# Scores of two cross-attention layers as one plain 32-bit product in place of three reduced-precision ones

## Chip, cores and metric

One Trainium2 chip, 8 cores, one program on all of them. Each core computes 128 rows of the output (half of one of four batches), and no data passes between cores. The metric is the time of one execution in microseconds, taken on the slowest core.

## The reference

Input: `x` (4, 256, 256), context `ctx` (4, 256, 256), a mask, and weights. A block with two cross-attention layers and an MLP comes first, then a grouped-query attention. The change touches only the scores of the two cross-attention layers (16 heads of 128):

```
for each of 2 layers:
    h  = layer_norm(x)
    qh = (h @ wq + bq)   -> 16 heads of 128
    kh = (ctx @ wk + bk) -> 16 heads of 128, and one learned key appended (257 keys)
    vh = (ctx @ wv + bv) -> the same, and one learned value appended
    logits  = qh . kh / sqrt(128)
    weights = softmax(logits)
    x = x + (weights @ vh) @ wo + bo
x = x + gelu(layer_norm(x) @ w_fc1 + b_fc1) @ w_fc2 + b_fc2
then: grouped attention over ctx (32 query heads of 8, 8 key heads), residual, layer norm
```

## The kernel before

Everything of one core stays on chip; only weights stream in. The two layers are cut into 16 groups `G` (8 for each layer) of two heads (`HG = 2`). For each group TensorE computes, in an order written out by hand:

- `query(G + 1)`: the next group's query, plain 32-bit, 4 products of 128 columns;
- `sum_values(G - 1)`: the weighted sum of values of the group before;
- the key and value jobs of later groups (`key_job`, `value_job`, listed by `key_value_jobs`): keys depend on the context alone, so they are computed ahead of their group. In layer 0 there are two jobs in each group, in layer 1 one;
- `turn_probs(G)`: transposes of the normalized probabilities into `PTb`;
- `scores(G + 1)`: into the two banks `Sb`;
- `output(G - 1)`: the output projection, accumulated in `Wb`.

Many products are computed in three parts (`three`): both factors are split into a high part, rounded to the reduced 32-bit type `fp32r`, and a low part, the rest; the product is low x high + high x low + high x high. Lines 1050 to 1052 of the rows are these three. ScalarE makes the high parts (`key_hi` line 573, `query_hi` line 610, `output_hi` line 622, weights `wkvh` line 594, `woh` line 600), VectorE most low parts (`key_lo` line 802, `query_lo` line 809, `output_lo` line 818, `wol` line 825), and GpSimd the low parts of the key and value weights (`wkvl` line 425). Projections of layer inputs (`query`, `sum_values`, and the last group's output, line 1160) are plain 32-bit products; each of those stands in the trace as two matmul rows, so its counts are doubled.

Keys of eight groups lie in a ring, `keys_hi` and `keys_lo`, 258 words a head (256 keys, the learned key, and a copy of it that makes the count even). GpSimd writes the learned keys (`learned_keys`, lines 434 and 436). Scores go on to VectorE (`row_max`, line 784), ScalarE (`exps`, line 631, into `prob`), VectorE (`normalize`), TensorE (transposes, line 1131), ScalarE (`turned_out`, line 639, into `PT`) and TensorE (weighted sum into `Ob`, line 1145).

Each engine works its own list in order, and a semaphore wait holds all that is queued behind it. On ScalarE the order of a group is `exps(G)`, `query_hi(G + 1)`, `output_hi(G - 1)`, output weights, `key_hi`, key and value weights, `turned_out(G)`. On VectorE it is `row_max(G)`, `normalize(G)`, `query_lo(G + 1)`, `output_lo(G - 1)`, then values, output weights and `key_lo` in an order that differs by group. All weight loads are issued from SyncE's queue; a slot is loaded again when its low part has been made. Between the layers (group 7) no next query can be computed, since it needs the new `x`; three more key jobs and three value jobs stand there.

Of the kernel before, what the change touches and what calls it, by code (L numbers as in the profile page):

```python
# [19 lines left out]
P = 128  # L20
# [88 lines left out]
def build(nc, first_d, wkv_d, wq_d, wo_d, rows_d, mask_d, w1_d, w2_d, gw_d, gmask_d, out_d):  # L109
    with ExitStack() as es:  # L110
        def sb(name, shape, dt=F32):
            return es.enter_context(nc.sbuf_tensor(name, shape, dt))
# [34 lines left out]
        keys_hi, keys_lo = sb("keys_hi", [P, RING * HG, TP], F32R), sb("keys_lo", [P, RING * HG, TP], F32R)  # L147
# [3 lines left out]
        Qh, Ql = sbs("Qh", 2, [P, HG, Q], F32R), sbs("Ql", 2, [P, HG, Q], F32R)  # L151
# [68 lines left out]
        k_done, v_done, k_hi, k_lo, v_out = sem("k_done"), sem("v_done"), sem("k_hi"), sem("k_lo"), sem("v_out")  # L220
        lk_hi = sem("lk_hi")
# [4 lines left out]
        q_done, q_hi, q_lo, scored, max_done = (sem(n) for n in ("q_done", "q_hi", "q_lo", "scored", "max_done"))  # L226
# [168 lines left out]
        def _(pool):  # L395
# [170 lines left out]
        def _(act):  # L566
            def key_hi(J):
                act.wait_ge(k_done, J + 1)

                if J >= RING:  # L570
                    act.wait_ge(scored, J - RING + 1)
                i = J % RING * HG
                act.activation(keys_hi[:, i:i + HG, 0:S], Kb[:, :, :], ACT.Copy).then_inc(k_hi, 1)  # L573

# [28 lines left out]
            def query_hi(G):  # L603
# [45 lines left out]
            key_hi(0)  # L649
# [3 lines left out]
            query_hi(0)  # L653
            value_weights_hi(1)
            key_hi(1)
# [8 lines left out]
            for G in range(GROUPS):  # L664
                mid, before, late, turning, last = key_value_jobs(G)
                exps(G)
                if G % NG < NG - 1:
                    query_hi(G + 1)
# [7 lines left out]
                for kind, J in mid:  # L676
                    if kind == "K":
                        key_hi(J)
# [12 lines left out]
                if G == NG - 1:  # L691
                    output_hi(G)
                if G == NG - 1:
                    weights_hi(LATE_SPLITS[0])
                    key_hi(9)
                    key_hi(10)
                    h_turned(1, NCOL + C_LS, NCOL + C_LO)
                    weights_hi(LATE_SPLITS[1])
                    key_hi(11)
                    query_hi(NG)  # L700
# [68 lines left out]
        def _(dve):  # L769
# [35 lines left out]
            def query_lo(G):  # L805
                layer, g = divmod(G, NG)
                dve.wait_ge(q_hi, G + 1)
                for h in range(HG):
                    ins = dve.scalar_tensor_tensor(
                        out=Ql[G % 2][:, h, :], in0=Qb[:, h * Q:(h + 1) * Q], scalar=col(layer, g * HG + h),  # L810
                        in1=Qh[G % 2][:, h, :].bitcast(F32), op0=ALU.add, op1=ALU.subtract)
                ins.then_inc(q_lo, 1)
# [51 lines left out]
            key_lo(0)  # L864
# [9 lines left out]
            query_lo(0)  # L874
            value_out(0)
            key_lo(1)
# [7 lines left out]
            for G in range(GROUPS):  # L884
# [8 lines left out]
                if G % NG < NG - 1:  # L893
                    query_lo(G + 1)
# [3 lines left out]
                for kind, J in mid:  # L898
                    if kind == early:
                        (key_lo if kind == "K" else value_out)(J)  # L900
# [4 lines left out]
                for kind, J in mid:  # L905
                    if kind == after:
                        (key_lo if kind == "K" else value_out)(J)
                if G == 0:
                    output_weights_lo(G)
                if G % NG == NG - 1:  # L910
# [7 lines left out]
                    for kind, J in before:  # L918
                        (key_lo if kind == "K" else value_out)(J)
# [7 lines left out]
                    for kind, J in late[:1]:  # L927
                        (key_lo if kind == "K" else value_out)(J)
                    normal(n)
                    for kind, J in late[1:]:  # L930
                        (key_lo if kind == "K" else value_out)(J)
# [4 lines left out]
                if G == NG - 1:  # L936
                    for kind, J in turning:
                        (key_lo if kind == "K" else value_out)(J)
                    query_lo(NG)
                    for kind, J in last:  # L940
                        (key_lo if kind == "K" else value_out)(J)
# [105 lines left out]
        def _(pe):  # L1047
# [21 lines left out]
            def key_job(J):  # L1069
# [7 lines left out]
                pe.wait_ge(k_lo, J)  # L1077
# [21 lines left out]
            def query(G):  # L1099
                pe.wait_ge(wq_in[G % RAW_QO], (G // RAW_QO + 1) * 16)  # L1100

                if G >= 1:
                    pe.wait_ge(q_lo, G)
# [8 lines left out]
            def scores(G):  # L1112
                pe.wait_ge(q_lo, G + 1)
                pe.wait_ge(k_lo, G + 1)
# [19 lines left out]
            def sum_values(G):  # L1134
# [5 lines left out]
                if G == LAST:  # L1140
                    pe.wait_ge(q_lo, GROUPS)
# [35 lines left out]
            def turn_grouped_keys(n):  # L1177

                if n == 0:
                    pe.wait_ge(kx_ready, TC * REP)  # L1180
                    pe.wait_ge(k_lo, GROUPS)
# [22 lines left out]
            for G in range(GROUPS):  # L1204
# [27 lines left out]
                if G == NG - 1:  # L1232

                    pe.wait_ge(q_lo, NG)
# [231 lines left out]
```

## Time and profile before

| | |
|---|---|
| timed runs | 157.99, 175.1, 174.6 us; median 174.6 |
| the profiled execution | 157.81 us, span of its slowest core 155.9 us |
| spans of the 8 cores | 155.4 to 155.9 us, granted TensorE clock 0.994 to 1.000 |
| busy time in the span | TensorE 147.7, weight loads 136.9, ScalarE 105.7, VectorE 104.1, GpSimd 88.6 us |
| moved from HBM | 25.05 MB |
| groups of layer 0 | first scores at 12.8 us, a steady group 6.5 us |
| groups of layer 1 | scores of group 8 at 73.9 us, a steady group 5.1 us |
| MLP and grouped attention | from 116 us to the end |

The span goes from the first to the last instruction of a core. A matmul's row lasts longer than its slot, since the next one starts while it drains; to read what TensorE's work costs, take distances of starts. A row of several like instructions (x8) gives the time from the first's start to the last's end.

### The profile page before, as it was taken

Reading aid. Unit: us, or ns where it says so; the run is one execution under the profiler, and the core shown is the slowest. Engines: PE = TensorE matmul, PEld = TensorE weight load, DVE = VectorE, ACT = ScalarE, POOL = GpSimd, SP = SyncE. Lnnn points to the kernel's source line nnn. Section 1 sums busy time; section 2 is a strip of 40 time slices with the busy share of each in tenths; the row PEclk is TensorE's granted clock in tenths of the full one; section 3 lists DMA queues with packets and bytes.
Section 4 is the critical chain, followed back from the end, with each engine's and each line's share of the span. In section 5 each row is a group of like instructions: output and inputs, shape, how many; then the busy total and the mean of one; then the engine's idle time right before and its main releaser. Section 6 shows DMA issues by size and latency. Waiting matters only on the chain.

```text
span 155.9 us, 3643 instructions; the slowest of 8 cores (155.4 to 155.9 us)
## 1 busy us (share of the span) xinstructions
PE 147.7 (95%) x1248; PEld 136.9 (88%) x1248; DVE 104.1 (67%) x330; ACT 105.7 (68%) x280; POOL 88.6 (57%) x97
## 2 busy tenths in 40 slices
PE   6799999999999999999999999999999999699990
PEld 5489999999999989999999999999998998477650
DVE  0278878977858767475689877887733018999943
ACT  3146966786595968526594978677428857999950
POOL 4046655272552828956249575990006999999300
PEclk9999999999999999999999999999999999999998
DMA  5999999999783759971995343189200000000000
GB/s 146 218 294 326 342 335 344 321 344 229 244 271 118 289 183 267 275 249 26 197 310 139 117 139 105 37 211 282 111 4 0 0 0 2 2 4 0 4 0 34
DMA packets 8946, 25.42 MB, mean 163 GB/s; under 512 B 1120, under 2 KB 1376, under 8 KB 8672
## 3 DMA queue, kind: packets, MB, share of 16 engines
q1 hardware_dynamic: 8928, 25.19, 53.3%
q8 instruction: 10, 0.16, 0.4%
q14 instruction: 8, 0.07, 0.1%
HBM read 25.05 MB, written 0.13 MB: 162 GB/s over the span
## 4 chain that ended last, share of the span: by engine, by line
PE 79%; DVE 10%; DMA 4%; issue 3%; ACT 2%; SPq 1%; DVEq 0%; ACTq 0%
PE Ob L1145 9%; PE Qb L1108 9%; DVE wqo_ring L968 6%; PE Kb L1050 5%; PE Kb L1051 5%; PE Kb L1052 5%; PE PTb L1131 4%; PE Vb L1050 4%; PE Vb L1052 4%; PE Vb L1051 4%; DMA wkv_ring<-wkv_dram 4%; PE Sb L1050 3%; PE Sb L1051 2%; PE Sb L1052 2%; PE Wb L1050 2%
## 5 line engine op out<-in xcount | busy, mean ns | idle before, releaser
L425 POOL TENSOR_TENSOR wkvl<-wkv_ring,wkvh 128x1024 fp32r<-128x1024 f32 (+1 forms) x15 | 33.1, 2206 | 35.5 <-ACT wkvh L594 32.3
L631 ACT ACTIVATE prob<-Sb,nmax 128x257 f32<-128x257 f32 x32 | 15.0, 474 | 12.9 <-DVE nmax L784 12.9
L573 ACT ACTIVATE keys_hi<-Kb 128x512 fp32r<-128x512 f32 x16 | 9.7, 606 | 14.2 <-PE Kb L1052 11.6
L1050 PE MATMUL Vb<-wkvh,cTl 128*128 128x256 f32 x60 | 17.9, 299 | 0.0
L1050 PE MATMUL Kb<-cTh,wkvl 128*128 128x256 f32 x60 | 17.4, 290 | 0.0
L1145 PE MATMUL Ob<-PT,values 128*128 128x128 f32 x124 | 16.8, 278 | 0.4 <-ACT PT L639 0.3
L1108 PE MATMUL Qb<-hT,wqo_ring 128*128 128x128 f32 x128 | 16.9, 275 | 0.0
L1051 PE MATMUL Kb<-cTl,wkvh 128*128 128x256 f32 x60 | 16.9, 281 | 0.0
L1052 PE MATMUL Kb<-cTh,wkvh 128*128 128x256 f32 x60 | 16.8, 281 | 0.0
L1051 PE MATMUL Vb<-wkvl,cTh 128*128 128x256 f32 x60 | 16.8, 280 | 0.0
L1052 PE MATMUL Vb<-wkvh,cTh 128*128 128x256 f32 x60 | 16.8, 280 | 0.0
L1145 PEld LDWEIGHTS Ob<-PT,values 128*128 128x128 f32 x124 | 15.1, 192 | 0.9 <-ACT PT L639 0.8
L1108 PEld LDWEIGHTS Qb<-hT,wqo_ring 128*128 128x128 f32 x128 | 15.8, 191 | 0.1
L802 DVE TENSOR_TENSOR keys_lo<-Kb,keys_hi 128x512 fp32r<-128x512 f32 x16 | 11.0, 689 | 5.8 <-ACT keys_hi L573 5.8
L417 POOL TENSOR_TENSOR vrow<-wkv_ring 128x256 f32<-128x256 f32 x16 | 12.3, 768 | 2.0 <-DMA wkv_ring<-wkv_dram 2.0
L789 DVE RECIPROCAL rsum<-sums 128x2 f32<-128x2 f32 x16 | 2.7, 166 | 16.0 <-ACT prob L631 16.0
L594 ACT ACTIVATE wkvh<-wkv_ring 128x1024 fp32r<-128x1024 f32 x12 | 12.8, 1063 | 0.0
L784 DVE TENSOR_REDUCE nmax<-Sb 128x1 f32<-128x257 f32 x32 | 12.0, 416 | 0.5 <-PE Sb L1052 0.5
L1050 PEld LDWEIGHTS Kb<-cTh,wkvl 128*128 128x128 f32 x60 | 11.3, 188 | 0.3 <-issue 0.2
L443 POOL TENSOR_TENSOR rstd<-rstd,minus_half 128x1 f32<-128x1 f32 x3 | 2.0, 664 | 16.9 <-DVE rstd L834 16.9
L1050 PEld LDWEIGHTS Vb<-wkvh,cTl 128*128 128x128 f32 x60 | 11.3, 189 | 0.2 <-DVE kvn L882 0.2
L639 ACT ACTIVATE PT<-PTb 128x512 f32<-128x512 f32 x16 | 9.6, 602 | 2.5 <-PE PTb L1131 2.5
(213 smaller groups left out, 457.0 us busy)
## 6 DMA issues: line engine op xcount, KB each, us to landing
wkv_ring<-wkv_dram SPq DMA_DIRECT2D x12, 768.0 KB, 7.1
wqo_ring<-wq_dram SPq DMA_DIRECT2D x16, 256.0 KB, 6.5
wqo_ring<-wo_dram SPq DMA_DIRECT2D x16, 256.0 KB, 6.5
wkv_ring<-w_dram SPq DMA_DIRECT2D x2, 1024.0 KB, 9.5
wkv_ring<-wkv_dram SPq DMA_DIRECT2D x7, 256.0 KB, 7.8
wkv_ring<-wkv_dram SPq DMA_DIRECT2D x2, 512.0 KB, 8.1
rows<-rows_dram SPq DMA_DIRECT2D x1, 704.0 KB, 8.9
gw<-gw_dram SPq DMA_DIRECT2D x1, 640.0 KB, 7.5
```

The source lines that it names most:

```text
L417: pool.tensor_tensor(vrow[J % SPLIT_KV][:, :], raw[:, NKV:NKV + GC], raw[:, NKV + GC:NPKV], ALU.subtract).then_inc(vrow_ready, 1)
L425: pool.tensor_tensor(wkvl[i][:, part], wkv[J % RAW_KV][:, part], wkvh[i][:, part].bitcast(F32), ALU.subtract).then_inc(wkv_lo, 1)
L573: act.activation(keys_hi[:, i:i + HG, 0:S], Kb[:, :, :], ACT.Copy).then_inc(k_hi, 1)
L594: act.activation(wkvh[J % SPLIT_KV][:, :], wkv[J % RAW_KV][:, 0:NKV], ACT.Copy).then_inc(wkv_hi, 1)
L631: act.activation(prob[:, h, :], Sb[h][:, 0:T1], ACT.Exp, bias=nmax[:, h:h + 1], accum_out=sums[:, h:h + 1]).then_inc(exp_done, 1)
L784: ins = dve.tensor_reduce(nmax[:, h:h + 1], Sb[h][:, 0:T1], AX.X, ALU.max, negate=True)
L802: dve.tensor_tensor(keys_lo[:, i:i + HG, 0:S], Kb[:, :, :], keys_hi[:, i:i + HG, 0:S].bitcast(F32), ALU.subtract).then_inc(k_lo, 1)
L1050: pe.matmul(out, w_lo, m_hi, start=first, stop=False)
L1051: pe.matmul(out, w_hi, m_lo, start=False, stop=False)
L1052: return pe.matmul(out, w_hi, m_hi, start=False, stop=final)
L1108: ins = pe.matmul(Qb[:, h * Q:(h + 1) * Q], wk_at(wq[G % RAW_QO], kc, h), hT[:, kc, :], start=(kc == 0), stop=(kc == KC - 1))
L1145: ins = pe.matmul(out, values[:, G % RING, t, h * K:(h + 1) * K], PT[G % 2][:, h, t, :], start=(t == 0), stop=(t == TC - 1))
```

## The change

The scores become one plain 32-bit product for each head. Keys and queries are kept whole: `keys` and `Qs` take the place of four arrays, VectorE copies the keys out of PSUM (`key_out`), and ScalarE's rounding of the keys, VectorE's query subtraction and GpSimd's subtraction of the learned keys are gone. ScalarE's query instruction stays and writes plain 32-bit numbers. The product has 257 columns. Waits on `k_lo` and `q_lo` become waits on `k_out` and `q_out`.

```
-        keys_hi, keys_lo = sb("keys_hi", [P, RING * HG, TP], F32R), sb("keys_lo", [P, RING * HG, TP], F32R)
+        keys = sb("keys", [P, RING * HG, TP])
-        Qh, Ql = sbs("Qh", 2, [P, HG, Q], F32R), sbs("Ql", 2, [P, HG, Q], F32R)
+        Qs = sbs("Qs", 2, [P, HG, Q])
...
 (GpSimd)
-                pool.tensor_copy(keys_hi[:, :, S:TP], col2).then_inc(lk_hi, 1)
-                pool.wait_ge(lk_hi, layer + 1)
-                pool.tensor_tensor(keys_lo[:, :, S:TP], col2, keys_hi[:, :, S:TP].bitcast(F32),
-                                   ALU.subtract).then_inc(lk_ready, 1)
+                pool.tensor_copy(keys[:, :, S:TP], col2).then_inc(lk_ready, 1)
...
 (ScalarE; key_hi and all its calls are removed)
-            def key_hi(J):
-                act.wait_ge(k_done, J + 1)
-                if J >= RING:
-                    act.wait_ge(scored, J - RING + 1)
-                i = J % RING * HG
-                act.activation(keys_hi[:, i:i + HG, 0:S], Kb[:, :, :], ACT.Copy).then_inc(k_hi, 1)
...
-                    ins = act.activation(Qh[G % 2][:, h, :], Qb[:, h * Q:(h + 1) * Q], ACT.Identity,
+                    ins = act.activation(Qs[G % 2][:, h, :], Qb[:, h * Q:(h + 1) * Q], ACT.Identity,
                                          bias=col(layer, g * HG + h))
-                ins.then_inc(q_hi, 1)
+                ins.then_inc(q_out, 1)
...
 (VectorE; query_lo and all its calls are removed, key_out stands wherever key_lo stood)
-            def key_lo(J):
-                dve.wait_ge(k_hi, J + 1)
+            def key_out(J):
+                dve.wait_ge(k_done, J + 1)
+
+                if J >= RING:
+                    dve.wait_ge(scored, J - RING + 1)
                 i = J % RING * HG
-                dve.tensor_tensor(keys_lo[:, i:i + HG, 0:S], Kb[:, :, :], keys_hi[:, i:i + HG, 0:S].bitcast(F32),
-                                  ALU.subtract).then_inc(k_lo, 1)
+                dve.tensor_copy(keys[:, i:i + HG, 0:S], Kb[:, :, :]).then_inc(k_out, 1)
...
 (TensorE)
             def scores(G):
-                pe.wait_ge(q_lo, G + 1)
-                pe.wait_ge(k_lo, G + 1)
+                pe.wait_ge(q_out, G + 1)
+                pe.wait_ge(k_out, G + 1)
                 pe.wait_ge(lk_ready, G // NG + 1)
...
-                    ins = three(Sb[h][:, 0:TP], [q[G % 2][:, h, :] for q in (Qh, Ql)],
-                                [k[:, G % RING * HG + h, :] for k in (keys_hi, keys_lo)], True, True)
+                    ins = pe.matmul(Sb[h][:, 0:T1], Qs[G % 2][:, h, :], keys[:, G % RING * HG + h, 0:T1], start=True,
+                                    stop=True)
                 ins.then_inc(scored, 1)
```

## Rows read from the trace of the kernel before

**Rows 1.** Busy time, share of the span and instructions of each engine (page, part 1).

```profile
PE 147.7 (95%) x1248; PEld 136.9 (88%) x1248; DVE 104.1 (67%) x330; ACT 105.7 (68%) x280; POOL 88.6 (57%) x97
```

**Rows 2.** Windows: length, busy PE, PEld, DVE, ACT, POOL, clock, DMA, GB/s.

```profile
31.80:38.30 6.50, 6.50 (x59) 6.50 (x58) 4.88 (x16) 4.62 (x13) 3.06 (x3) 1.00 1.00 295
```

**Rows 3.** Timeline of TensorE in a steady group: start, duration, line, operation.

```profile
28.36 0.28 PE L1050 MATMUL Kb<-cTh,wkvl 128*128 128x256 f32 x1
...
29.79 0.60 PE L1131 MATMUL PTb<-identity,prob 128*128 128x128 f32 x4
...
30.95 0.28 PE L1050 MATMUL Wb<-woh,Ol 128*128 128x256 f32 x1
```

**Rows 4.** Timeline of TensorE, output of the last group and what follows.

```profile
115.44 1.03 PE L1160 MATMUL Wb<-wqo_ring,Of 128*128 128x256 f32 x4
116.30 0.60 PE L1189 MATMUL Kb<-identity,Kx 128*128 128x128 f32 x4
```

**Rows 5.** Groups by line and shape: busy us, mean ns, idle before.

```profile
L573 ACT ACTIVATE keys_hi<-Kb 128x512 fp32r<-128x512 f32 x16 | 9.7, 606 | 14.2 <-PE Kb L1052 11.6 <-PE Kb L1059 2.6
...
L802 DVE TENSOR_TENSOR keys_lo<-Kb,keys_hi 128x512 fp32r<-128x512 f32 x16 | 11.0, 689 | 5.8 <-ACT keys_hi L573 5.8
...
L978 DVE COPY values<-Wb 128x512 f32<-128x512 f32 x7 | 4.7, 678 | 0.0
...
L809 DVE SCALAR_TENSOR_TENSOR Ql<-Qb,first,Qh 128x128 fp32r<-128x128 f32 x32 | 9.7, 344 | 1.1 <-ACT Qh L610 1.1
...
L436 POOL TENSOR_TENSOR keys_lo<-lk,keys_hi 128x32 fp32r<-128x32 f32 x2 | 0.5, 256 | 0.2
```

**Rows 6.** Timeline, group 1: query subtraction, transposes, first output matmul.

```profile
22.94 0.61 DVE L809 SCALAR_TENSOR_TENSOR Ql<-Qb,first,Qh 128x128 fp32r<-128x128 f32 x2
23.08 0.66 PE L1131 MATMUL PTb<-identity,prob 128*128 128x128 f32 x4
...
24.44 0.28 PE L1050 MATMUL Wb<-woh,Ol 128*128 128x256 f32 x1
```

**Rows 7.** Timeline of ScalarE and TensorE, groups 6 and 7.

```profile
56.01 0.60 ACT L573 ACTIVATE keys_hi<-Kb 128x512 fp32r<-128x512 f32 x1 [1.70 <-PE Kb L1052]
56.16 0.36 PE L1050 MATMUL Sb<-keys_hi,Ql 128*128 128x258 f32 x1
...
57.45 0.59 ACT L639 ACTIVATE PT<-PTb 128x512 f32<-128x512 f32 x1
...
58.09 1.16 PE L1145 MATMUL Ob<-PT,values 128*128 128x128 f32 x8 [0.27 <-ACT PT L639]
...
61.93 1.16 PE L1145 MATMUL Ob<-PT,values 128*128 128x128 f32 x8
```

**Rows 8.** Timeline between the layers: subtraction of keys 10 and key job 11.

```profile
69.14 0.69 DVE L802 TENSOR_TENSOR keys_lo<-Kb,keys_hi 128x512 fp32r<-128x512 f32 x1
...
69.67 0.27 PE L1175 MATMUL Ob<-identity,xn 128*128 128x128 f32 x1
...
69.97 0.35 PE L1050 MATMUL Kb<-cTh,wkvl 128*128 128x256 f32 x1
```

**Rows 9.** Timeline of TensorE around the scores of group 8.

```profile
73.64 0.28 PE L1052 MATMUL Vb<-wkvh,cTh 128*128 128x256 f32 x1
...
74.70 1.05 PE L1108 MATMUL Qb<-hT,wqo_ring 128*128 128x128 f32 x8
```

**Rows 10.** Timeline of TensorE in group 10.

```profile
87.61 0.63 PE L1131 MATMUL PTb<-identity,prob 128*128 128x128 f32 x4
...
88.92 0.28 PE L1050 MATMUL Wb<-woh,Ol 128*128 128x256 f32 x1
```

**Rows 11.** Timeline of TensorE, end of layer 1.

```profile
110.14 1.13 PE L1145 MATMUL Ob<-PT,values 128*128 128x128 f32 x8
...
112.67 0.66 PE L1131 MATMUL PTb<-identity,prob 128*128 128x128 f32 x4
...
114.07 0.65 PE L1145 MATMUL Ob<-PT,values 128*128 128x128 f32 x4
```

More of the change, by code:

```diff
@@ L225, in build @@
         x_new, x_biased_ready = sem("x_new"), sem("x_biased_ready")
-        q_done, q_hi, q_lo, scored, max_done = (sem(n) for n in ("q_done", "q_hi", "q_lo", "scored", "max_done"))
+        q_done, q_out, scored, max_done = (sem(n) for n in ("q_done", "q_out", "scored", "max_done"))
         exp_done, rsum_done, normed = sem("exp_done"), sem("rsum_done"), sem("normed")
@@ L601, in output_weights_hi, with query_out @@
                                ACT.Copy).then_inc(wo_hi, 1)
-            def query_hi(G):
+            def query_out(G):
                 layer, g = divmod(G, NG)
@@ L652, in _ @@
             key_weights_hi(1)
-            query_hi(0)
+            query_out(0)
             value_weights_hi(1)
-            key_hi(1)
             key_weights_hi(2)
@@ L667, in _ @@
                 if G % NG < NG - 1:
-                    query_hi(G + 1)
+                    query_out(G + 1)
                 if G % NG:
@@ L675, in _ @@
                     key_weights_hi(3)
-                for kind, J in mid:
-                    if kind == "K":
-                        key_hi(J)
                 if G == 0:
@@ L797, in normalize @@
                 ins.then_inc(normed, 1)
-            def key_lo(J):
-                dve.wait_ge(k_hi, J + 1)
+            def key_out(J):
+                dve.wait_ge(k_done, J + 1)
+                if J >= RING:
+                    dve.wait_ge(scored, J - RING + 1)
                 i = J % RING * HG
-                dve.tensor_tensor(keys_lo[:, i:i + HG, 0:S], Kb[:, :, :], keys_hi[:, i:i + HG, 0:S].bitcast(F32),
-                                  ALU.subtract).then_inc(k_lo, 1)
[L805 to L812, printed above, removed]
+                dve.tensor_copy(keys[:, i:i + HG, 0:S], Kb[:, :, :]).then_inc(k_out, 1)
             def output_lo(G):
@@ L863, in _ @@
                                   ALU.mult).then_inc(cols_scaled, 1)
-            key_lo(0)
+            key_out(0)
             dve.wait_ge(cols_scaled, LAYERS)
@@ L873, in _ @@
             key_weights_lo(1)
-            query_lo(0)
             value_out(0)
-            key_lo(1)
+            key_out(1)
             def grouped_bias():
@@ L892, in _ @@
                 normalize(G)
-                if G % NG < NG - 1:
-                    query_lo(G + 1)
                 if G % NG:
@@ L899, in _ @@
                     if kind == early:
-                        (key_lo if kind == "K" else value_out)(J)
+                        (key_out if kind == "K" else value_out)(J)
                 if 0 < G < LAST and G != NG:
@@ L906, in _ @@
                     if kind == after:
-                        (key_lo if kind == "K" else value_out)(J)
+                        (key_out if kind == "K" else value_out)(J)
                 if G == 0:
@@ L918, in _ @@
                     for kind, J in before:
-                        (key_lo if kind == "K" else value_out)(J)
+                        (key_out if kind == "K" else value_out)(J)
                     dve.wait_ge(wo_done, G + 1)
@@ L927, in _ @@
                     for kind, J in late[:1]:
-                        (key_lo if kind == "K" else value_out)(J)
+                        (key_out if kind == "K" else value_out)(J)
                     normal(n)
                     for kind, J in late[1:]:
-                        (key_lo if kind == "K" else value_out)(J)
+                        (key_out if kind == "K" else value_out)(J)
                     if G == NG - 1:
@@ L937, in _ @@
                     for kind, J in turning:
-                        (key_lo if kind == "K" else value_out)(J)
-                    query_lo(NG)
+                        (key_out if kind == "K" else value_out)(J)
                     for kind, J in last:
-                        (key_lo if kind == "K" else value_out)(J)
+                        (key_out if kind == "K" else value_out)(J)
             dve.wait_ge(fc2_done, 2)
@@ L1075, in key_job @@
                     pe.wait_ge(wkv_lo, J)
-                pe.wait_ge(k_lo, J)
+                pe.wait_ge(k_out, J)
                 for h in range(HG):
@@ L1102, in query @@
                 if G >= 1:
-                    pe.wait_ge(q_lo, G)
+                    pe.wait_ge(q_out, G)
                 for h in range(HG):
@@ L1140, in sum_values @@
                 if G == LAST:
-                    pe.wait_ge(q_lo, GROUPS)
+                    pe.wait_ge(q_out, GROUPS)
                 for h in range(HG):
@@ L1180, in turn_grouped_keys @@
                     pe.wait_ge(kx_ready, TC * REP)
-                    pe.wait_ge(k_lo, GROUPS)
+                    pe.wait_ge(k_out, GROUPS)
                 elif n == 1:
@@ L1232, in _ @@
                 if G == NG - 1:
-                    pe.wait_ge(q_lo, NG)
+                    pe.wait_ge(q_out, NG)
                     turn_x(1)
```

9 lines of the change are left out of this document (2 added, 7 removed).

## Prediction

> **What bounds the kernel now.** I read the engine totals first. TensorE is busy 95% of the span; the other engines lie between 57% and 68% [rows 1]. A busy matmul row is not proof of a full engine, because matmuls overlap, so I looked next at one steady group of layer 0, 31.80 to 38.30 us. There TensorE is busy for all 6.50 us at a granted clock of 1.00, VectorE for 4.88 and ScalarE for 4.62 [rows 2]. The start-to-start distances then tell the same [rows 3]: the four transposes lie in one row of 0.60 us, and one such matmul lasts 0.27 (the row at 69.67 in rows 8), so they start (0.60 - 0.27) / 3 = 0.11 apart and fill 0.44; the twelve key matmuls start (29.79 - 28.36) / 12 = 0.119 apart; and 0.44 with six score matmuls at 0.12 fills the 1.16 us from 29.79 to 30.95 with nothing left over. So in a steady group every tenth of a microsecond added to TensorE's work is paid in full, and work taken from ScalarE or VectorE returns nothing by itself. It returns something only where TensorE stands still for one of them. Those places are the second thing to find, and because a matmul row lasts 0.28 us while its successor may start after 0.12, a wait of under about 0.15 us leaves no idle time in the rows: it has to be read as a distance that is longer than in a steady group.
>
> **The plain product, the cost.** A group's scores are now six matmuls (three for each of two heads) of 258 columns. They take 1.16 - 0.44 = 0.72 us, 0.120 each [rows 3]. After the change there are two 32-bit products of 257 columns. No row of before shows that product in this place, but the output projection of the last group is the same kind with 256 columns: two products appear as four matmul rows, and the next work starts 0.86 us after the first of them, at 116.30 against 115.44 [rows 4], so 0.215 each and 0.43 for a product. With one column more that is 0.863 us for a group, against 0.72: +0.142 us, and for 16 groups **+2.27 us**. Bounds: each start is read to 0.01 us, so the 0.72 and the 0.86 may each be off by 0.01, and the price is 0.12 to 0.16 a group, 1.9 to 2.5 us. The 257th column is odd, and that is not shown for TensorE; I take the value of rows 4, which is the nearest.
>
> 0.43 us for 256 columns is 3.6 times the 0.119 of one reduced matmul of 256 columns [rows 4, 3]. If it came to four times what a reduced matmul costs, 4 x 0.12 for each head, a group would pay 0.96 us, +0.24, and 16 groups +3.8 us; that is a rival below. The Trainium skill ("FP8 and Floating Point Precision", TensorE Precision Notes) speaks against the change in this way: true FP32 makes four passes through the array, where the kernel now makes three. By that rule the trace agrees in the number of passes, and each is somewhat cheaper than a reduced matmul.
>
> **What leaves ScalarE and VectorE.** ScalarE loses 16 roundings of keys of 0.606 us (9.7 us); its query instructions stay, only their output type differs. VectorE swaps 16 subtractions of 0.689 us for 16 copies of the same 128x512 out of PSUM. Copies of that shape elsewhere take 0.678 [rows 5], so the copy itself saves nothing; it does start up to 0.6 us earlier, because it waits for TensorE's keys and no longer for ScalarE. VectorE also loses 32 query subtractions of 0.344 us, a pair in 0.61 [rows 6]. GpSimd loses two operations of 0.256 us [rows 5]. None of that is a gain while TensorE is full. The new wait of the key copy on VectorE stands ahead of the next group's row maximum; the copy can start when the last key matmul ends, and the scores whose maximum is queued behind it end about 1.1 us after that (0.44 transposes and 0.72, now 0.86, scores [rows 3]), so a 0.69 us copy is over before. Both were true of the subtraction only just: it started 0.6 us later. No DMA is moved. ScalarE reaches the weight rounding of its queue up to 1.5 us earlier, so GpSimd's split and with it the loads on SyncE's queue may be triggered earlier; with TensorE busy for all of a steady group [rows 2] it waits for no load there, so I put that at zero, from -0.3 to +0.3.
>
> **Where TensorE waits today for what is removed.** Six places:
> 1. Group 1. The low part of the query (22.94 to 23.55) is what the scores wait for; from the first transpose to the first output matmul it is 24.44 - 23.08 = 1.36 against 1.16 [rows 6, 3]. The high part, which is all that remains, came from ScalarE far earlier. Gain **0.20**.
> 2. Groups 6 and 7, where there is no next query on TensorE to cover. On ScalarE the rounding of keys starts at 56.01, after the key matmuls; the weight rounding (1.05 us) and the copy of the transposed probabilities (57.45 to 58.04) stand behind it, and the weighted sum starts at 58.09 after 0.27 of idle time [rows 7], 0.43 with the 0.16 by which a row of 0.28 outlasts its slot of 0.12. Without the key rounding the weight rounding can run before, and the copy at about 56.4 to 57.0. So this wait goes. But the next one grows: from the scores of group 7 the chain is maximum 0.75, exponentials 1.0, output part 0.5, rounding of the output weights 0.5, weights 1.05, probabilities 0.60, all on ScalarE after the maximum, and it decides when the next weighted sum starts (61.93 today). It becomes shorter only by the 0.2 us in which ScalarE waited for the late first sum, while TensorE's own score work becomes 0.14 longer. From the scores at 56.16 to 61.93 I find 5.77 - 0.18 = 5.59, so against 5.77 + 0.14 a gain of **0.32**, not 0.43 and more.
> 3. The eleventh key job waits for the subtraction of keys 10 (69.14 to 69.83). It starts at 69.97; unheld it would start at 69.79, 0.12 after the transpose at 69.67 [rows 8]. The copy is no shorter, but GpSimd's queue, which computes the deviation on which VectorE stands before it, is 0.26 shorter. Gain **0.20**.
> 4. The scores of group 8, too, wait for the low part of the query. The last value matmul starts at 73.64, the next query at 74.70 [rows 9]: 1.06, where 0.12 + 0.72 would do, so 0.22. Gain **0.21**.
> 5. Group 10: 88.92 - 87.61 = 1.31 against 1.16 [rows 10, 3]. Gain **0.15**. The other groups of layer 1 show under 0.1 and are not counted.
> 6. The end of layer 1. VectorE's backlog delays the last values and the last maximum; the weighted sum at 110.14 is 0.11 late, the transposes at 112.67 come 2.53 after it (eight sum matmuls at 0.11 and twelve value matmuls at 0.119 fill 2.31), and the last sum 1.40 after those, where 1.15 would do [rows 11]. The first two, 0.33, go with the two query subtractions. Of the last 0.25 only 0.06 goes, since the copy of the probabilities (0.60) still lies between. Gain **0.39**.
>
> The wait of one value job for the biased keys of the last block stays: row maximum, output weights and bias follow the scores as before. At the start nothing changes: the scores of group 0 are reached by TensorE after the low query is there. The tail after 115 us has none of the changed operations.
>
> Sum: 2.27 - (0.20 + 0.32 + 0.20 + 0.21 + 0.15 + 0.39 = 1.47) = +0.80. The profiled execution took 157.81 us, with a span of 155.9 and 1.9 around it, so I predict **158.6 us**, +0.5%. The median shown, 174.6, stands 10.6% above it; the other times are 157.99 and 175.1. The forecast is for an execution like the profiled one and the 157.99. The waits could give 0.9 to 2.0 (reading each to 0.1, six of them), and with the price of 1.9 to 2.5 and 0.3 for the loads the forecast's own range is 157.4 to 159.7.
>
> **Rivals.**
> - *The waits do not come back.* Each is replaced at once by another input that is as late (exponentials for the transposes, the output part for the output). For it: place 2, where that is visible. Against it: in places 1, 4 and 5 the high query is long there. It gives 157.81 + 2.27 = 160.1 us. Chance 0.14.
> - *A head's product costs four reduced matmuls of 0.12*, with the waits gone as forecast: 157.81 + 3.8 - 1.5 = 160.1, the same place. Rows 4 speak against it, with 0.43 in place of 0.48. Chance 0.04. It is the skill's four passes, priced at a reduced one.
> - *The product is much dearer, slower than before.* The rows 4 product has 256 columns and a row of its own; the keys here lie at a step of 258 words, with an odd count. If the second half of each product could not start before the first is done, a half would cost the whole of its row, 1.03 - 3 x 0.215 = 0.385 us [rows 4], in place of 0.215, and 16 groups 64 x 0.17 = 10.9 us more than forecast: 169.5. It is over 2% slower from 0.25 us a half (64 x 0.0365 = 2.3 us more, with the sum's 0.8 above). Nothing in rows 4 hints at it. Chance 0.10 for any price of 0.25 or more.
> - *More is freed than I see.* Short waits under 0.1 in all 16 groups vanish (16 x 0.08 = 1.3), as ScalarE and VectorE stand 10 us freer: 157.3, and with a price at the lower bound 156.9. Against it: rows 3 add up without a rest. Chance 0.10; to be over 2% faster it would have to give 4 us, 0.03.
> - *The change does nothing to TensorE* (a plain product costs what three reduced ones do): 157.81 - 1.47 = 156.3. It would need 0.18 a half, below any row here. Chance 0.04, in the rest below.
>
> **How the numbers follow.** Forecast 0.58, 160.1 0.18, far slower 0.10, faster cases 0.14. The range 156.9 to 160.5 leaves out the far slower case and the ends of the faster ones. Two per cent, 3.2 us, is about what a measurement of this kernel tells from no change: faster 0.04, same 0.86, slower 0.10.
>
> **What the profile after would show.** Score rows of about 0.38 us, four a group, starting 0.215 apart; a steady group of layer 0 of 6.64 us; no idle before the sum of group 6 at about 58.8; two VectorE rows fewer between two maxima, and TensorE at 95% again. I am wrong if the four halves take over 0.9 us, if the transposes-to-output distance of groups 1, 8 or 10 stays 0.15 above that of a steady group, or if ScalarE's weight rounding waits for a load with the probabilities behind it.

## The result and the profile after

The changed kernel takes 158.4 us where the kernel before takes 158.0: the ratio is 1.0025, with a 95% interval of 1.0015 to 1.0035, so +0.4 us. The forecast was +0.8 us. (The median of 174.6 shown for before comes from executions in which some cores ran at a lower clock; both kernels have them, and all times and ratios here leave them out.)

Spans differ among the cores of one execution by up to 0.8 us here, mostly by when the first work of TensorE starts. Therefore I use a second measure for the stages the change touches, called *the layers* below: from the first query product (10.22 us in the core shown before) to the first key transposes of the last block (116.30, [rows 4]), as the mean over the 8 cores of the profiled execution. Before it is 106.06 us, after 106.39: +0.33. The rest after it is 35.43 and 35.44.

The engine totals of after, core 1, answer to [rows 1]: TensorE as before, VectorE 5.3 and ScalarE 7.5 us freer.

```profile
PE 148.0 (95%) x1216; PEld 136.7 (87%) x1216; DVE 98.8 (63%) x298; ACT 98.2 (63%) x264; POOL 89.5 (57%) x95
```

TensorE's timeline in the group that answers to [rows 3], and the next two starts of queries. Columns are start, duration, engine, line, operation. Where a view ended inside a row, as in the two rows of queries here, the row counts only the instructions inside the view (x7, x6 of eight); its start is right.

```profile
30.26 0.60 PE L1100 MATMUL PTb<-identity,prob 128*128 128x128 f32 x4
30.69 1.03 PE L1089 MATMUL Sb<-keys,Qs 128*128 128x257 f32 x4
...
31.38 0.47 PE L1019 MATMUL Wb<-woh,Ol 128*128 128x256 f32 x1
31.68 0.28 PE L1020 MATMUL Wb<-wol,Oh 128*128 128x256 f32 x1
...
32.27 0.94 PE L1077 MATMUL Qb<-hT,wqo_ring 128*128 128x128 f32 x7
...
38.90 0.83 PE L1077 MATMUL Qb<-hT,wqo_ring 128*128 128x128 f32 x6
```

The four halves are one row of 1.03 us, and a half lasts 0.380, so they start (1.03 - 0.38) / 3 = 0.217 apart; the forecast had 0.2158. The first output matmul behind them (0.47) carries the switch; count from one kind of matmul to the same kind. A steady group of layer 0 takes 38.90 - 32.27 = 6.63 us; the forecast had 6.64, before it was 6.50. The mean of the last four steady periods on all eight cores is 6.62, against 6.51 before.

The places answering to [rows 6] to [rows 11], same columns, all of core 1:

```profile
23.62 0.60 PE L1100 MATMUL PTb<-identity,prob 128*128 128x128 f32 x4
...
25.65 1.05 PE L1077 MATMUL Qb<-hT,wqo_ring 128*128 128x128 f32 x8
...
55.16 1.06 ACT L582 ACTIVATE wkvh<-wkv_ring 128x1024 fp32r<-128x1024 f32 x1
56.74 0.60 PE L1100 MATMUL PTb<-identity,prob 128*128 128x128 f32 x4
...
57.18 1.03 PE L1089 MATMUL Sb<-keys,Qs 128*128 128x257 f32 x4
57.38 0.60 ACT L627 ACTIVATE PT<-PTb 128x512 f32<-128x512 f32 x1 [1.16 <-PE PTb L1100]
...
58.77 1.05 PE L1114 MATMUL Ob<-PT,values 128*128 128x128 f32 x8
...
62.65 1.10 PE L1114 MATMUL Ob<-PT,values 128*128 128x128 f32 x8
...
69.59 0.68 DVE L785 COPY keys<-Kb 128x512 f32<-128x512 f32 x1
...
70.32 0.27 PE L1144 MATMUL Ob<-identity,xn 128*128 128x128 f32 x1
70.42 0.36 PE L1019 MATMUL Kb<-cTh,wkvl 128*128 128x256 f32 x1
...
111.09 1.05 PE L1114 MATMUL Ob<-PT,values 128*128 128x128 f32 x8
...
113.40 0.60 PE L1100 MATMUL PTb<-identity,prob 128*128 128x128 f32 x4
...
114.70 0.48 PE L1114 MATMUL Ob<-PT,values 128*128 128x128 f32 x2
```

Group 1 now takes 2.03 us from transposes to query, the same as a steady one (32.27 - 30.26 = 2.01). ScalarE rounds weights 9 at 55.16, ahead of the transposes at 56.74, where before it did so behind them, and the sum of group 6 starts at 58.77 with no idle time; the forecast said about 58.8. The next sum, at 62.65, still ends a chain that is longer than TensorE's own work, as forecast, but a shorter one than forecast: from the scores of group 7 it starts 5.47 us later (62.65 - 57.18), where the forecast had 5.59 and before had 5.77. Key job 11 starts 0.10 after the transpose, where it was 0.30 [rows 8]. At the end, sum to transposes is 2.31 and transposes to sum 1.30, where it was 2.53 and 1.40 [rows 11].

### The profile page after: what moved, and what is told of

It is laid out like the page before. It is cut to its first block, busy times and chain, and to the rows that moved or that the text cites. A ratio compares the mean times of both kernels' runs of the same rounds, so it can differ in the third digit from the quotient of the medians.

```text
span 156.6 us, 3529 instructions; the slowest of 8 cores (155.8 to 156.6 us)
## 1 busy us (share of the span) xinstructions
PE 148.0 (95%) x1216; PEld 136.7 (87%) x1216; DVE 98.8 (63%) x298; ACT 98.2 (63%) x264; POOL 89.5 (57%) x95
## 4 chain that ended last, share of the span: by engine, by line
PE 80%; DVE 11%; DMA 4%; issue 2%; POOL 1%; SPq 0%; DVEq 0%; POOLq 0%
PE Qb L1077 9%; PE Ob L1114 9%; PE Sb L1089 9%; DVE wqo_ring L937 6%; PE Vb L1019 5%; PE Kb L1019 5%; PE PTb L1100 5%; PE Kb L1020 5%; PE Kb L1021 5%; PE Vb L1020 4%; PE Vb L1021 4%; DMA first<-first_dram 4%; PE Wb L1019 3%; PE Wb L1021 2%; PE Wb L1020 2%
## 5 line engine op out<-in xcount | busy, mean ns | idle before, releaser
L424 POOL TENSOR_TENSOR wkvl<-wkv_ring,wkvh 128x1024 fp32r<-128x1024 f32 (+1 forms) x15 | 34.8, 2317 | 34.7 <-ACT wkvh L582 22.8
L1089 PE MATMUL Sb<-keys,Qs 128*128 128x257 f32 x64 | 16.5, 380 | 0.0
L757 DVE TENSOR_TENSOR values<-Vb,vrow 128x512 f32<-128x512 f32 x16 | 11.0, 687 | 3.4 <-PE Vb L1021 1.6
L785 DVE COPY keys<-Kb 128x512 f32<-128x512 f32 x16 | 11.0, 689 | 2.2 <-PE Kb L1021 1.1
L791 DVE SCALAR_TENSOR_TENSOR Ol<-Ob,first,Oh 128x128 fp32r<-128x128 f32 x30 | 9.1, 347 | 4.1 <-ACT Oh L610 4.0
```

The lines of the kernel that those rows point to most:

```text
L424: pool.tensor_tensor(wkvl[i][:, part], wkv[J % RAW_KV][:, part], wkvh[i][:, part].bitcast(F32), ALU.subtract).then_inc(wkv_lo, 1)
L757: dve.tensor_tensor(values[:, J % RING, :, :], Vb[:, :, :], row, ALU.add).then_inc(v_out, 1)
L1089: ins = pe.matmul(Sb[h][:, 0:T1], Qs[G % 2][:, h, :], keys[:, G % RING * HG + h, 0:T1], start=True, stop=True)
```

## Experiments

Each ratio is to the kernel before, run in alternating rounds with it on the same chip. The two sides of the change come first, each alone.

**The relief without the dearer product.** In the changed kernel:

```
-                    ins = pe.matmul(Sb[h][:, 0:T1], Qs[G % 2][:, h, :], keys[:, ..., 0:T1], start=True, stop=True)
+                    ins = three(Sb[h][:, 0:TP], [Qs[G % 2][:, h, :]] * 2, [keys[:, ..., :]] * 2, True, True)
```

(with `keys` and `Qs` in the reduced type, so that the three products can read them)

> The changed kernel with three reduced-precision products of 258 columns again in each head, all three on the same unsplit keys and queries, so TensorE's work is that of before and the work of the other engines is that of after (left out: the low parts of keys and queries, so the scores are only rounded ones). Theory A (the removed work returns the waits at the six places, and only them): the waits of the prediction gave 1.47 us, the trace of after suggests 1.7, so 1.4 to 1.8 us faster than before, ratio about 0.990. Rival (the waits do not come back, and the plain product was simply cheaper than read): ratio 1.000, within 0.3 us. Rival (many small waits come back too): 2.5 us or more, ratio 0.984.

**The dearer product without the relief.** In the kernel before:

```
-                    ins = three(Sb[h][:, 0:TP], [q[G % 2][:, h, :] for q in (Qh, Ql)], ...)
+                    ins = pe.matmul(Sb[h][:, 0:T1], Qh[G % 2][:, h, :].bitcast(F32),
+                                    keys_hi[..., 0:T1].bitcast(F32), start=True, stop=True)
```

> The kernel before with only its score product changed: one plain 32-bit product of 257 columns on the high parts of keys and queries; all low parts are still made and waited for (left out of the result: the low parts in the scores). Theory A as predicted (0.142 us a group): 2.27 us slower than before, ratio 1.0144. Theory B (the price is 0.12 to 0.13 a group, as the periods of the steady groups of after read): 1.9 to 2.1 us slower, ratio 1.012 to 1.013. If the product is cheap and the waits play no part: 0.4 us, ratio 1.0025.

| kernel | ratio, 95% interval | the layers, us | steady group, layer 0 |
|---|---|---|---|
| before | 1 | 106.06 | 6.50 |
| relief_only | 0.9861 (0.9827 to 0.9895) | 104.17 | 6.47 |
| plain_only | 1.0092 (1.0056 to 1.0128) | 107.63 | 6.66 |
| after | 1.0025 (1.0015 to 1.0035) | 106.39 | 6.63 |

The steady groups are read from the starts of two queries in each timeline. First plain_only (core 0), then relief_only (core 0), where the sums of groups 6 and 7 stand too:

```profile
32.13 1.05 PE L1108 MATMUL Qb<-hT,wqo_ring 128*128 128x128 f32 x8
...
38.79 0.94 PE L1108 MATMUL Qb<-hT,wqo_ring 128*128 128x128 f32 x7
```

```profile
31.57 1.05 PE L1077 MATMUL Qb<-hT,wqo_ring 128*128 128x128 f32 x8
...
38.04 1.05 PE L1077 MATMUL Qb<-hT,wqo_ring 128*128 128x128 f32 x8
...
55.61 0.60 PE L1099 MATMUL PTb<-identity,prob 128*128 128x128 f32 x4
...
57.47 1.05 PE L1113 MATMUL Ob<-PT,values 128*128 128x128 f32 x8
```

The relief alone gives 1.89 us in the layers, more than the forecast's 1.47 and a little more than the 1.4 to 1.8 expected. The product, put on top of it, costs 106.39 - 104.17 = 2.22 us, close to the forecast's 2.27. Put into the kernel before, it costs only 1.57, less than the 1.9 to 2.3 expected. Yet a steady group pays the same in both pairs, 0.16 by these two starts, and 0.15 as the mean of four periods on eight cores (6.62 - 6.47 and 6.66 - 6.51); the missing 0.65 went where TensorE waits. Counted from the first query, plain_only (core 0) lags before (core 3) by 0.32 us ahead of group 1 and by 0.21 behind it, by 0.88 at the scores of group 7 and 0.80 at the query of group 8, by 1.69 at the last scores and 1.50 at the end: there TensorE's longer work ran into a wait that it had anyway. So the two parts do not add: they are +1.57 and -1.89, sum -0.32, and together +0.33. Each wait that the relief takes away lays a piece of the price open. The intervals of the ratios in this set are wide, since the executions of before scattered from 158.01 to 159.72; the layers' lengths carry the reading.

**The price by itself.** The changed kernel with each plain product issued twice, and the kernel before with its three products issued twice (`for _ in range(2):` around either).

> The changed kernel with each plain score product issued twice. The price of a pair of plain products by itself: 4 halves of 0.2155, 0.86 us a group, 13.8 us over 16 groups, less what small waits cover (0.3 us): 171.8 us. If a plain product beside reduced ones is really cheaper than read from the last group's output (0.84 a group) it is 13.4. If the halves did not overlap: 24 us.

> The kernel before with the three reduced products of each score issued twice. Their price by itself: 6 x 0.12 = 0.72 us a group, 11.5 us over 16 groups and 0.72 between steady groups; beside the doubled plain product, whose steady groups came out 0.86 longer, this gives the difference of the two products, 0.14 a group. If the reduced products cost 0.74, as the difference of the steady periods of the two kernels (0.12) would have it, 11.8 and 0.74.

Measured: ratios 1.0977 (1.0933 to 1.1020) and 1.0806 (1.0777 to 1.0834). The starts of two neighbouring steady queries, double_plain (core 0), then double_three (core 0):

```profile
49.69 1.05 PE L1077 MATMUL Qb<-hT,wqo_ring 128*128 128x128 f32 x8
...
57.17 1.05 PE L1077 MATMUL Qb<-hT,wqo_ring 128*128 128x128 f32 x8
```

```profile
48.98 1.05 PE L1108 MATMUL Qb<-hT,wqo_ring 128*128 128x128 f32 x8
...
56.22 1.06 PE L1108 MATMUL Qb<-hT,wqo_ring 128*128 128x128 f32 x8
```

7.48 - 6.63 = 0.85 us for the pair of plain products and 7.24 - 6.50 = 0.74 for the six reduced ones: 0.11, where the steady periods above gave 0.16 and the forecast had 0.142. Single periods, read to 0.01 us at each start and differing a little from group to group, do not carry this difference. The mean of four periods on all eight cores does: 7.49 - 6.62 = 0.87 and 7.23 - 6.51 = 0.72, so 0.15, the same as the steady groups of relief_only, plain_only, before and after give.

The layers of the two kernels rose by 15.4 and 12.4 us, more than 16 times these (13.9 and 11.5). The rest comes from one place, group 9. Core 0 of double_three:

```profile
86.27 2.35 POOL L425 TENSOR_TENSOR wkvl<-wkv_ring,wkvh 128x1024 fp32r<-128x1024 f32 x1 [5.73 <-ACT wkvh L594]
86.76 2.41 DVE L825 TENSOR_TENSOR wol<-wqo_ring,woh 128x512 fp32r<-128x512 f32 x1
...
89.56 0.39 PE L1050 MATMUL Vb<-wkvh,cTl 128*128 128x256 f32 x1 [1.72 <-DVE kvn L882]
```

Here VectorE's subtraction of the output weights, which takes 0.68 us alone, starts while GpSimd splits weights, takes 2.41 us, and TensorE idles 1.72 us for what is queued behind it. In double_plain it takes 2.10 us and TensorE idles 1.42. The next experiments meet the same two instructions.

**Is 257 an odd count?** The changed kernel with `0:TP` (258) in place of `0:T1` (257).

> The changed kernel with 258 columns, an even count, in the plain score product. If an odd count costs TensorE nothing, 64 halves with one column more take 64 x 0.0008 = 0.05 us more: same as the changed kernel, ratio to before 1.002 to 1.003, a half 0.216. If odd were slow, it is faster than the changed kernel by 0.3 us or more.

Ratio 1.0038 (1.0025 to 1.0052), layers 106.60; a half lasts 0.381 against 0.380. An even count gains nothing. It may cost 0.2 us; the intervals overlap.

**Which removed work returns which wait?** First the kernel before without the queries' low part (`query_lo` and its calls removed, `[Qh, Qh]` in the three products):

> The kernel before without the low part of the queries: VectorE's query subtraction is gone, TensorE runs the same three reduced products with the high part in its place (left out: the queries' low part). Theory A (the removal of the query subtraction returns the waits of group 1, of the scores of group 8, of groups 10 and 11 and of the end of layer 1; the removal of the key rounding returns groups 6 and 7 and key job 11): about 0.25 + 0.2 + 0.25 + 0.4 = 1.1 us faster over the layers, ratio 0.993, and the idle time before the weighted sum of group 6 and the wait of key job 11 stay. Rival (VectorE's whole backlog matters, of which the key subtraction is the half): 0.5 us or less.

Ratio 0.9940 (0.9924 to 0.9957), 0.76 us in the layers, less than the 1.1 expected: on core 0 the places of the query's low part came back, but the end of layer 1 gave 0.17 in place of 0.4. Groups 6 and 7 are as before: the weighted sum waits 0.26 us for the probabilities, like [rows 7]. Core 0 of no_query_low:

```profile
57.66 1.16 PE L1141 MATMUL Ob<-PT,values 128*128 128x128 f32 x8 [0.26 <-ACT PT L639]
```

Then without the keys' split (`key_hi` and its calls removed, the copy in place of `key_lo`, `[keys_hi, keys_hi]` in the products):

> The kernel before without the split of the keys: VectorE copies them, ScalarE's rounding is gone, TensorE runs the same three reduced products with the copied keys in place of the low part; the queries stay split (left out: the keys' low part). relief_only gave 1.89 us in the layers and no_query_low 0.76; if the two parts add, 1.1 us here, ratio 0.993. By places: groups 6 and 7 0.4, key job 11 0.2, and the rest is what ScalarE and VectorE win by starting earlier, the end of layer 1 above all. If it is 0.6 only, the two parts need each other at the end of layer 1 and at group 1.

This one only takes work away, and it is 10 us slower: ratio 1.0627 (1.0603 to 1.0652). The timelines of VectorE and GpSimd in a steady group show why, core 0 of no_key_split:

```profile
37.86 2.37 POOL L425 TENSOR_TENSOR wkvl<-wkv_ring,wkvh 128x1024 fp32r<-128x1024 f32 x1 [4.31 <-ACT wkvh L591]
37.96 2.82 DVE L815 TENSOR_TENSOR wol<-wqo_ring,woh 128x512 fp32r<-128x512 f32 x1
...
45.67 2.37 POOL L425 TENSOR_TENSOR wkvl<-wkv_ring,wkvh 128x1024 fp32r<-128x1024 f32 x1 [4.30 <-ACT wkvh L591]
45.77 2.81 DVE L815 TENSOR_TENSOR wol<-wqo_ring,woh 128x512 fp32r<-128x512 f32 x1
```

Without the key rounding ScalarE rounds the weights for GpSimd some 2 us earlier against TensorE's work: before, it starts 0.69 us behind the transposes (36.98 against 36.29, core 3), without the key rounding 1.31 ahead of them (34.64 against 35.95, core 0 of nks_wol_first below). GpSimd's split then starts 0.10 us ahead of VectorE's subtraction of the output weights, and that subtraction, 0.68 us alone, ends only 0.55 us after GpSimd's instruction. Copies, maxima and probabilities are queued behind it, and a group takes 7.8 us, 1.3 more than a steady one. Five or six groups of each core have the meeting. To test that and nothing else, the subtraction was moved ahead of the copy of values on VectorE, in this kernel and in the changed one:

```
+                if 0 < G < LAST and G != NG:
+                    output_weights_lo(G)
                 for kind, J in mid:
                     if kind == early:
                         (key_out if kind == "K" else value_out)(J)
-                if 0 < G < LAST and G != NG:
-                    output_weights_lo(G)
```

> no_key_split with one order on VectorE changed: the subtraction of the output weights stands ahead of the copy of values, so it starts some 0.6 us earlier, before GpSimd's split of weights (left out as there: the keys' low part). Theory (the 10 us come from the subtraction waiting for the whole of GpSimd's instruction): no subtraction over 1 us, and the time falls to that of removed key work, ratio 0.990 to 0.995. Rival (something else in the removal of the key rounding costs it, the copies' earlier start or the loads): ratio stays above 1.03.

> The changed kernel with the same order on VectorE. There the subtraction starts 0.15 us ahead of GpSimd's split and holds it (2.74 us in place of 2.37). If this meeting costs the changed kernel nothing on TensorE's path: same as the changed kernel, ratio to before 1.002 to 1.003, with GpSimd's split back at 2.37. If the 0.4 us of GpSimd matter between the layers: 0.2 us less, 1.001.

nks_wol_first, core 0, and its ratio 0.9947 (0.9927 to 0.9968), 0.76 us in the layers:

```profile
35.01 0.68 DVE L815 TENSOR_TENSOR wol<-wqo_ring,woh 128x512 fp32r<-128x512 f32 x1
35.78 2.40 POOL L425 TENSOR_TENSOR wkvl<-wkv_ring,wkvh 128x1024 fp32r<-128x1024 f32 x1 [2.84 <-ACT wkvh L591]
```

The 10 us are gone. The meeting of the two instructions is their cause, shown by one changed order. Not all of the 10 us is the meeting itself: the layers are 6.8 us longer on core 0, which kept its clock. On cores 2, 3, 4, 5 and 7 the granted clock fell as well, to 0.50 (1.2 GHz in place of 2.4) for some microseconds between 66 and 74 us, behind a stretch in which TensorE stood still for most of the time; core 1 stood still about as long and kept 1.00. Core 2:

```profile
66.00:70.00 4.00, 0.71 (x7) 0.51 (x6) 2.87 (x11) 2.43 (x8) 0.85 (x1) 1.00 0.33 86
70.00:74.00 4.00, 4.00 (x22) 3.84 (x21) 1.43 (x3) 1.36 (x3) 3.26 (x3) 0.57 0.88 344
```

(Columns as in [rows 2].) The slowest core sets the time, so this loss is part of it; on cores 4 and 5 the clock was at 0.81 from 132 us on, too, which nothing here explains.

The changed kernel stands at the same edge, on the good side by 0.15 us in groups 2 to 6 and by only 0.07 in group 9 (80.45 against 80.52). What keeps it there is VectorE's own relief: relief_only, which is no_key_split without the query subtraction, has no subtraction over 1.01 us. Core 1 of after:

```profile
42.90 0.68 DVE L798 TENSOR_TENSOR wol<-wqo_ring,woh 128x512 fp32r<-128x512 f32 x1
43.05 2.75 POOL L424 TENSOR_TENSOR wkvl<-wkv_ring,wkvh 128x1024 fp32r<-128x1024 f32 x1 [3.19 <-DVE values L757]
```

Here GpSimd is the one held, 2.75 in place of 2.37, and nobody waits for that: with the earlier subtraction (after_wol_first) the split is back at 2.38 and the time is the same, ratio 1.0025 (1.0014 to 1.0037).

**Orders.** The kernel before with weights 9 rounded ahead of keys 8 on ScalarE in group 6:

```
+                if G == 6:
+                    weights_hi(9)
                 for kind, J in mid:
                     if kind == "K":
                         key_hi(J)
```

> The kernel before with one order on ScalarE changed: in group 6 the rounding of weights 9 stands ahead of the rounding of keys 8. Theory A (at groups 6 and 7 the wait of the weighted sum comes from the key rounding that holds weights and probabilities on ScalarE): the idle time before the sum of group 6 goes, and 0.3 to 0.5 us come back, ratio 0.997 to 0.998. Rival (the second wait, in group 7, takes all of it): same time, ratio 1.000.

Ratio 0.9976 (0.9953 to 0.9999), 0.29 us in the layers: the sum of group 6 starts without a wait. Then, on top of it, `grouped_bias()` ahead of `output_weights_lo(NG)` in group 9 (before_bias), the probabilities of group 7 ahead of weights 10 on ScalarE (before_orders), and these last two in the changed kernel (after_pt7_bias):

> The kernel before with two orders changed: the rounding of weights 9 ahead of keys 8 on ScalarE (as in the run before this), and in group 9 on VectorE the biased keys and values of the last block ahead of the output weights' low part. The value job of group 9 starts 0.23 us late for them. If the output weights are not wanted early: 0.23 us more than weights_first, ratio 0.996 to 0.997. Rival (the output matmuls then wait, or the delayed load does): no gain over weights_first, 0.998.

> As before_bias, and in group 7 the copy of the transposed probabilities ahead of the rounding of weights 10 on ScalarE. The weighted sum of group 7 then starts when the output matmuls are done, some 0.3 us earlier; but GpSimd's split and, behind it, the deviation of the layer norm come up to 0.6 us later, and the transposes of x wait. Theory: the two cancel, within 0.2 us of before_bias. Rival: the sum gains its 0.3 and nothing is given back, ratio 0.994.

> The changed kernel with the same two late orders: probabilities ahead of weights 10 in group 7, biased keys ahead of the output weights in group 9. The second gives 0.23 us, the first up to 0.3 or nothing; ratio to before 1.0025 - 0.0015 to 0.003, so 0.9995 to 1.001.

All three expectations missed. Ratios 1.0178 (1.0157 to 1.0199) and 1.0263 (1.0241 to 1.0285). In the third, some cores had a lower granted clock in every execution, so it has no ratio; in the profiled one cores 0 and 1 were at 0.81 from 92 us to the end, and on the six others the layers took 109.4 us, 3.0 more than after. Core 0 of before_bias, group 9:

```profile
79.31 0.41 DVE L884 TENSOR_TENSOR kvn<-Vb,rows 128x256 f32<-128x256 f32 x1
...
79.53 2.39 POOL L425 TENSOR_TENSOR wkvl<-wkv_ring,wkvh 128x1024 fp32r<-128x1024 f32 x1 [5.02 <-ACT wkvh L594]
...
79.64 2.83 DVE L827 TENSOR_TENSOR wol<-wqo_ring,woh 128x512 fp32r<-128x512 f32 x1
...
83.52 0.66 PE L1133 MATMUL PTb<-identity,prob 128*128 128x128 f32 x4 [1.74 <-DVE prob L796]
```

The biased keys do come earlier, and the value job with them, but the subtraction behind them now starts 0.11 us after GpSimd's split instead of 0.2 before it, takes 2.83 us, and TensorE idles 1.74 us for the probabilities. It is the same edge again, on all eight cores, and in the two other kernels too (2.83 us in before_orders, 2.68 in after_pt7_bias). On cores 5 and 7 of before_bias the granted clock then fell to 0.50 for some microseconds, which made their layers 1.5 to 2.1 us longer than those of the other six; core 0 idled as long and kept 1.00.

The further loss of before_orders stands between the layers. Core 4:

```profile
65.68 2.41 POOL L425 TENSOR_TENSOR wkvl<-wkv_ring,wkvh 128x1024 fp32r<-128x1024 f32 x1
...
68.73 0.56 POOL L443 TENSOR_TENSOR rstd<-rstd,minus_half 128x1 f32<-128x1 f32 x1
```

GpSimd's split, behind which the layer norm's deviation stands, starts at 65.68 where it started at 64.06 in before_bias (core 4); the deviation follows at 68.73 in place of 67.12, and the query of group 8 comes 1.4 us later. The expectation had this chain, at 0.6 us.

**A mixture.** The kernel before, with plain product, copied keys and unsplit queries in groups 1, 8, 10 and 15 alone (`PLAIN = (1, 8, 10, 15)`; their keys and queries lie in a tile that is idle until the last block):

> The kernel before with the plain product, the copied keys and the unsplit queries in four of the sixteen groups alone: 1, 8, 10 and 15, whose scores or transposes wait for the low parts; the other twelve keep three reduced products. Theory (the price is 0.14 us for each plain group, the gain belongs to a few places): price 4 x 0.14 = 0.56; gains 0.25 (group 1) + 0.4 (groups 6 and 7, since keys 8 are no longer rounded on ScalarE) + 0.2 (key job 11, keys 10) + 0.2 (scores 8) + 0.2 (group 10) + 0.3 to 0.4 (end) = 1.6; 1.0 us faster, ratio 0.993 to 0.994. Rival (the gain is spread over all groups, or the freed places hand the wait on): ratio 0.997 or more.

Ratio 0.9965 (0.9952 to 0.9978), 0.59 us in the layers: faster than both kernels, by less than the 1.0 us expected. On core 0 groups 6 and 7 and the end returned what was expected, 0.36 and 0.33; key job 11 did not come earlier, and the transposes of group 1 showed no gain above the price (on core 3 they did, 0.22).

## Why the prediction was off

**The product's price** was right: 2.27 us forecast, 2.22 measured on top of the relief. Rows of another product, with 256 columns, were a fair measure of it. The four passes at the price of reduced ones (160.1) and the halves that do not overlap (169.5) are both refuted by halves 0.217 apart. The prediction reads from the trace that it agrees with four passes; the trace does not show passes. It shows two matmul rows for a product, which together cost 3.6 times a reduced one.

**The sum of the returned waits is the step that failed.** It was put at 1.47 us and the relief alone gave 1.89, inside the 0.9 to 2.0 allowed for it; so +0.80 became +0.33 in the layers and +0.4 in the time, half of the forecast. Comparing the distances of relief_only (core 0) with those of before (core 3), place by place:

| place | forecast | measured |
|---|---|---|
| start, up to group 1 | 0 | 0.08 |
| 1 group 1 | 0.20 | 0.29 |
| steady groups 2 to 6 | 0 | 0.16 |
| 2 groups 6 and 7 | 0.32 | 0.44 |
| 3 key job 11 | 0.20 | 0.20 |
| 4 scores of group 8 | 0.21 | 0.23 |
| 5 groups 10 and 11 | 0.15 | 0.27 |
| 6 end of layer 1 | 0.39 | 0.40 |

The table adds up to 2.07 for these two cores; the mean over eight is the 1.89. The six places were the right ones; they were sized too small, at 1.47 against 1.83, and what lies outside them was not nothing. Of the rest the rows show four parts. I read only the transposes-to-output distance in group 1 and left out the 0.08 by which the transposes were late themselves. I dropped what was under 0.1 (group 11). (Places 3 and 4 went in as 0.20 and 0.21 where the distances give 0.18 and 0.22, which moves the sum by 0.01.) In place 2 I let the second wait give back only the 0.2 us in which ScalarE waited for the late first sum, and it gave more: from the start of the exponentials to that of the output's high part it was 1.26 us (58.03 to 59.29, core 3 of before) and is 0.92 in after (59.04 to 59.96, core 1), which is why the sum came 5.47 us after the scores and not 5.59. And a steady group does become 0.03 shorter (6.509 to 6.475, mean of eight cores), although its distances seemed to add up without a rest. About half of that sits in the twelve matmuls of the value job; why they run closer is open. The rival "more is freed than I see" described this in part, at a third of the size I gave it. The rival in which the waits do not come back is refuted: relief_only shows they do.

**Costs of the freed engines at nothing** was right in the sum and wrong as reasoning. I looked for loads that earlier weight rounding might trigger, and not for what it would meet on the way. The rounding came not up to 1.5 us but 2.3 us earlier against the transposes (from 0.69 behind them to 1.59 ahead, 28.67 against 30.26, core 1 of after); GpSimd's split moved towards VectorE's subtraction, and the change came to rest 0.07 us from a meeting that cost TensorE 1.7 us of idle time in before_bias. Taking away the key rounding alone fell over that edge: that half of the relief made a kernel 6% slower than the whole change.

The Trainium skill ("SBUF — State Buffer", SBUF: two separate sides) states the rule for it: VectorE with two SBUF inputs and a GpSimd instruction that reads SBUF take one pair of ports by turns, each for a whole instruction. The trace agrees in both directions, 0.68 to 2.82 us for VectorE, 2.37 to 2.75 for GpSimd.

Of what the profile was to show, these came: the halves, the steady group, the sum of group 6 at 58.77, TensorE at 95%.

## What to carry to other kernels

When the bound engine gets more work and its neighbours less, price the two sides separately and expect them not to add: a wait hides part of a new price, and removing the wait lays it open. Before moving or removing work on one engine, list which instructions of the others it lets start earlier, and check each against the two-input instructions on VectorE and GpSimd that it may then meet; here a start 0.1 us on the wrong side made one instruction 2.1 us longer, and each group 1.3. If TensorE then stands still, look at its granted clock behind the gap: on some cores here it halved for a few microseconds. Sum the small lateness too, by comparing a whole group's period and not only the one distance where the wait is visible.

## What the runs showed of the hardware that was not expected

A VectorE subtraction of two SBUF operands of 128x512, 0.68 us alone, took 2.81 to 2.83 us when it started 0.10 us after a GpSimd subtraction of 2.37 to 2.39 us, that is, it ended about 0.55 us after GpSimd's. Started 0.49 and 0.79 us after it, it took 2.41 and 2.10 us and ended 0.54 to 0.55 us after it as well (double_three, double_plain). With VectorE 0.15 us ahead, GpSimd's instruction took 2.75 us, only 0.4 more. After the same idle time of 1.72 to 1.74 us in before_bias, two of eight cores had the granted clock at 0.50 for some microseconds and six did not. Plain 32-bit products of 257 and 258 columns differ by 0.001 us in the row of a half.
